# A fused attention, FFN and S4D layer on one core: order of VectorE and GpSimd work in the attention stage, and a last pass by row tiles

**Trace summary.** How to read it: one execution, slowest core, us unless ns; L and a number is a source line. 1 busy time by engine, 2 the same in 40 slices (tenths; PEclk the granted TensorE clock), 3 DMA queues, 4 the chain that set the end, 5 groups by cost and what they waited for, 6 DMA issues and landing times.

```text
span 129.0 us, 2086 instructions
## 1 busy us (share of the span) xinstructions
PE 116.4 (90%) x666; PEld 77.1 (60%) x666; DVE 96.1 (75%) x224; ACT 77.3 (60%) x146; POOL 87.9 (68%) x172
## 2 busy tenths in 40 slices
PE   5997979977999999999999999989999879999930
PEld 5885548536767858746559545557446456455720
DVE  0499999999965587758675899947899944956471
ACT  2235368627966466957955368865578774486700
POOL 2256899999999888983333578889978860049631
PEclk9999999999999999999999999999999999999999
DMA  3999900000000000000000000000000000002204
GB/s 95 304 315 365 329 28 3 5 0 0 0 3 0 3 5 0 0 0 0 0 0 5 0 0 0 0 3 5 0 0 3 0 0 5 0 0 81 81 0 163
DMA packets 5666, 5.80 MB, mean 45 GB/s; under 512 B 1124, under 2 KB 5144, under 8 KB 5656
## 3 DMA queue, kind: packets, MB, share of 16 engines
q1 hardware_dynamic: 4776, 5.65, 13.1%
q10 hardware_dynamic: 816, 0.02, 0.4%
q0 software_dynamic: 64, 0.02, 0.1%
HBM read 4.63 MB, written 1.05 MB: 44 GB/s over the span
## 4 chain that ended last, share of the span: by engine, by line
PE 53%; DVE 26%; POOL 9%; issue 5%; DMA 2%; ACT 2%; POOLq 0%; DVEq 0%; ACTq 0%
PE psum L1170 21%; PE psum L1185 11%; PE psum L1109 7%; PE psum L1084 5%; POOL rstd L283 4%; DVE stats L680 4%; DVE down_raw L769 3%; DVE grid L760 3%; PE psum L1049 3%; PE psum L1131 2%; DMA x_in<-in_x 2%; DVE grid L761 2%; PE psum L1097 2%; POOL f_tail L439 2%; ACT h_rows L547 2%
## 5 line engine op out<-in xcount | busy, mean ns | idle before, releaser
L439 POOL TENSOR_TENSOR f_tail<-fused,f_head 128x512 f16<-128x512 f32 x12 | 14.3, 1189 | 15.7 <-ACT f_head L600 15.6
L595 ACT ACTIVATE gated<-psum,scales 128x512 f32<-128x512 f32 x24 | 16.4, 682 | 13.4 <-PE psum L1170 13.3
L1185 PE MATMUL psum<-down,f_head 128*128 128x256 bf16 x96 | 22.0, 273 | 0.5 <-POOL f_tail L439 0.5
L932 DVE SCALAR_TENSOR_TENSOR fused<-psum,up_scales_fit,gated 128x512 f32<-128x512 f32 x24 | 17.6, 738 | 5.9 <-PE psum L1170 3.6
L1185 PE MATMUL psum<-down,f_tail 128*128 128x256 bf16 x96 | 22.0, 272 | 0.0
L600 ACT ACTIVATE f_head<-fused 128x512 f16<-128x512 f32 x24 | 14.9, 621 | 2.5 <-DVE fused L932 2.4
L939 DVE TENSOR_TENSOR f_tail<-fused,f_head 128x512 f16<-128x512 f32 x12 | 8.7, 727 | 10.3 <-ACT f_head L600 10.3
L283 POOL TENSOR_TENSOR rstd<-var_eps,neg_half 128x2 f32<-128x2 f32 x16 | 13.1, 820 | 2.4
L1170 PE MATMUL psum<-h_head,up 128*128 128x512 f16 x48 | 14.3, 379 | 0.0
L1170 PE MATMUL psum<-h_tail,up 128*128 128x512 f16 x48 | 14.3, 379 | 0.0
L1170 PE MATMUL psum<-h_tail,gate 128*128 128x512 f16 x48 | 14.3, 379 | 0.0
(11 more groups left out here) (167 smaller groups left out, 260.0 us busy)
## 6 DMA issues: line engine op xcount, KB each, us to landing
x_in<-in_x SPq DMA_DIRECT2D x4, 256.0 KB, 4.5
out<-x_in SPq DMA_DIRECT2D x4, 256.0 KB, 2.1
qkv_sb<-in_qkv SPq DMA_DIRECT2D x3, 256.0 KB, 4.3
gate_raw<-in_gate_w SPq DMA_DIRECT2D x1, 768.0 KB, 6.4
up_raw<-in_up_w SPq DMA_DIRECT2D x1, 768.0 KB, 8.2
down_raw<-in_down_w SPq DMA_DIRECT2D x1, 768.0 KB, 9.9
wo_sb<-in_o_proj SPq DMA_DIRECT2D x1, 256.0 KB, 5.3
down_scale_all<-in_down_scale SPq DMA_DIRECT2D x1, 128.0 KB, 9.8
```

The lines of the kernel that those rows point to most:

```text
L439: pool.tensor_tensor(f_tail[:, m, :], fused[:, m % FUSED, :], f_head[:, m, :], ALU.subtract).then_inc(f_tail_by_pool, 1)
L595: act.activation(gated[:, m % 2, :], psum[:, BANK_GATE[m % 2], :], ACT.Silu, scale=gate_scales[:, m:m + 1]).then_inc(gated_ready, 1)
L932: dve.scalar_tensor_tensor(out=fused[:, m % FUSED, :], in0=psum[:, BANK_UP[m % 2], :], scalar=up_scales_fit[:, m:m + 1], in1=gated[:, m % ...
L1185: last = pe.matmul(column(BANK_DOWN[t // 2], H * (t % 2), H), part[:, m, t * P:t * P + P], down16[:, m, :], start=(m == 0 and t % 2 == 0 a ...
```

**Old kernel.**

| | before |
|---|---|
| median of 3 runs | 130.63 us (130.6 to 130.78) |
| the profiled execution's own time | 130.82 us |
| its span | 129.0 us |
| PE busy | 116.4 us (90%) |
| DVE busy | 96.1 us (75%) |
| POOL busy | 87.9 us (68%) |
| ACT busy | 77.3 us (60%) |
| chain that ended last: PE / DVE / POOL | 53% / 26% / 9% |
| TensorE clock granted | full in all 40 slices |

**Task.**

```python
x = x + attn(layernorm(x))
x = x + ffn(layernorm(x))     # silu(h @ Wg * sg) * (h @ Wu * su) @ Wd * sd
x = x + s4d(layernorm(x))     # two taps per channel: t = 0 and t = 1
x = x + ffn(layernorm(x))
```

**Change tried.** In the attention stage, DVE no longer runs the weight work in one stretch. `weight_grid` is split into `grid_begin` and `grid_end`, `lift_down` and `lower_down` into halves, and `v_half`, `row_max` and `g_chunk` stand between the pieces. The four row statistics of batch entry 1 go through POOL in one call, ACT copies `wvo` before `g_part(0)`, and the checks of the largest weight move into the first FFN pass, after m = 1, 3 and 4. POOL makes the power `bound` and the normed rows' scales earlier, and most of the taps later; the taps are spread after m = 4 instead of m = 1, into another bank. In the last FFN pass the last column tile is worked in two halves, the last two tiles of `down` go row tile by row tile, each row tile into a bank of its own, and the last store is split in two, one half issued by ACT.

```diff
         out_tiles = out.rearrange("b (t p) h -> p (b t) h", p=P)
         tile_of = [(b, t) for b in range(B) for t in range(T)]
+        BANK_LAST = BANK_DOWN + BANK_H
+
+        def down_columns(n, t):
+            if n == 2 * B - 1:
+                return psum[:, BANK_LAST[t], 0:H]
+            return psum[:, BANK_DOWN[t // 2], H * (t % 2):H * (t % 2) + H]
+
+        HALVES = (slice(0, S // 2), slice(S // 2, S))
+
+        def parts_of(n, m):
+            return enumerate(HALVES) if n == 2 * B - 1 and m == M - 1 else [(0, slice(0, S))]
+
         block = ctx.enter_context(nc.Block())
@@ -245,11 +257,12 @@
                 sp.wait_ge(x4_by_pool, k + 2)
                 store(slice(k, k + 2))
-            for t in (0, 2):
-                sp.wait_ge(x4_by_pool, T + t // 2 + 1)
-                sp.wait_ge(x4_by_dve, t // 2 + 1)
-                store(slice(T + t, T + t + 2))
-            sp.wait_ge(out_stored, 16 * (K // 2))
+            sp.wait_ge(x4_by_pool, T + 1)
+            sp.wait_ge(x4_by_dve, 1)
+            store(slice(T, T + 2))
+            sp.wait_ge(x4_by_pool, T + 2)
+            store(slice(T + 2, T + 3))
+            sp.wait_ge(out_stored, 16 * (K // 2 + 1))
         @block.gpsimd
         def _(pool):
@@ -412,26 +425,25 @@
             for k in range(0, T, 2):
                 inverse_std(0, k, 2, twice=True)
             constants()
-            for k in range(T, K, 2):
-                inverse_std(0, k, 2, twice=True, negative_mean=True)
+            inverse_std(0, T, T, twice=True, negative_mean=True)
             round_weight(0, gate16, gate_up_ready)
             x_plus_scales()
             angle_squares()
             round_weight(1, up16, gate_up_ready)
+            inverse_std(1, 0, 2, negative_mean=True)
             taps_begin()
-            inverse_std(1, 0, 2, negative_mean=True)
-            taps_middle()
             pool.wait_ge(bound_squared, 1)
             pool.tensor_tensor(bound[:, 4, :], bound[:, 3, :], pos_half[:], ALU.pow).then_inc(bound_ready, 1)
             inverse_std(1, 2, 2, negative_mean=True)
-            taps_end()
             pool.wait_ge(fit_ready, 1)
-            pool.wait_ge(down_rounded, 1)
+            pool.wait_ge(down_rounded, 2)
             for m in range(M):
                 pool.tensor_scalar(down16[:, m, :], down_q[:, m, :], bound[:, 6, m:m + 1], 1.0, ALU.mult,
                                    ALU.mult).then_inc(down_ready, 1)
             inverse_std(1, T, 2, negative_mean=True)
+            taps_middle()
             inverse_std(1, T + 2, 2, negative_mean=True)
+            taps_end()
             def tail(n, m):
@@ -516,9 +528,9 @@
                 act.wait_ge(shift_ready[0], k - T + 1)
                 act.activation(normed[:, k, :], x_in[:, k, :], ACT.Identity, scale=rstd[:, 0, k:k + 1],
                                bias=neg_mean_rstd[:, 0, k:k + 1]).then_inc(z_by_act, 1)
-            g_part(0)
             act.wait_ge(wvo_made, 1)
             act.activation(wvo[:].rearrange("p c n -> p (c n)"), psum[:, BANK_WVO, :], ACT.Copy).then_inc(wvo_ready, 1)
+            g_part(0)
             xn_chunk(1)
             act.wait_ge(trig_in, 1)
...
             def copy_taps():
                 act.wait_ge(taps_spread, 1)
-                act.activation(taps_all[:].rearrange("p k h -> p (k h)"), psum[:, BANK_DOWN[1], :],
+                act.activation(taps_all[:].rearrange("p k h -> p (k h)"), psum[:, BANK_H[0], :],
                                ACT.Copy).then_inc(taps_loaded, 1)
@@ -622,8 +635,6 @@
                 gate(n, 0)
                 gate(n, 1)
                 head(n, 0)
-                if n == 0:
-                    copy_taps()
                 gate(n, 2)
                 head(n, 1)
                 if n == 0:
@@ -644,19 +655,24 @@
                     for k in (T + 2, T + 3):
                         normalise(1, k, x1)
                 gate(n, 4)
+                if n == 3:
+                    put_mean_back(T)
+                    put_mean_back(T + 2)
                 head(n, 3)
                 if n in (1, 2):
                     normalise(3, tiles[0], x3)
                     normalise(3, tiles[1], x3)
+                if n == 0:
+                    copy_taps()
                 gate(n, 5)
                 head(n, 4)
                 if n in (1, 2):
                     normalise(3, tiles[2], x3)
                     normalise(3, tiles[3], x3)
-                if n == 3:
-                    put_mean_back(T)
-                    put_mean_back(T + 2)
                 head(n, 5)
+
+            act.wait_ge(x4_by_dve, 2)
+            act.dma_start(out_tiles[:, K - 1, :], x4[:, K - 1, :]).then_inc(out_stored, 16)
         @block.vector
         def _(dve):
@@ -858,20 +878,21 @@
             first_stats(T + 2)
             exp_times_dt()
             reduce_angle()
-            weight_grid(0)
+            grid_begin(0)
+            grid_end(0)
             g_chunk(0)
-            weight_grid(1)
+            grid_begin(1)
             xn_chunk(1)
-            weight_grid(2)
-            lift_down()
+            grid_end(1)
+            grid_begin(2)
+            v_half(0)
             row_max(0)
-            v_half(0)
-            lower_down()
+            grid_end(2)
+            row_max(1)
+            lift_down(0)
             g_chunk(1)
-            row_max(1)
-            dve.wait_ge(gate_up_ready, 1)
-            largest_weight(0)
-            magnitude()
+            lift_down(1)
+            lower_down(0)
             v_half(1)
             for k in range(2, K):
                 row_max(k)
@@ -881,17 +902,21 @@
                 if k == K - 1:
                     fit_powers()
                 attention_out(k - 2)
+                if k == 4:
+                    lower_down(1)
+                    magnitude()
             attention_out(K - 2)
             h_tails(0)
             attention_out(K - 1)
             dve.wait_ge(down_scale_loaded, 16)
...
             def ffn_scale(j):
                 k, t = j % K, j % T
-                dve.wait_ge(down_made, j // 2 + 1)
-                dve.tensor_tensor(scaled_down[:, k, :], psum[:, BANK_DOWN[t // 2], H * (t % 2):H * (t % 2) + H],
-                                  down_scale_all[:], ALU.mult).then_inc(down_read, 1)
+                dve.wait_ge(down_made, j // 2 + 1 if j < 3 * T else 3 * T // 2 + j % T + 1)
+                dve.tensor_tensor(scaled_down[:, k, :], down_columns(j // T, t), down_scale_all[:], ALU.mult).then_inc(down_read, 1)
             def x2_stats(tiles):
@@ -929,15 +954,17 @@
                 if m - FUSED in POOL_TAILS[n]:
                     dve.wait_ge(f_tail_by_pool, M // 2 * n + POOL_TAILS[n].index(m - FUSED) + 1)
-                dve.scalar_tensor_tensor(out=fused[:, m % FUSED, :], in0=psum[:, BANK_UP[m % 2], :],
-                                         scalar=up_scales_fit[:, m:m + 1], in1=gated[:, m % 2, :],
-                                         op0=ALU.mult, op1=ALU.mult).then_inc(fused_ready, 1)
+                for _, cols in parts_of(n, m):
+                    dve.scalar_tensor_tensor(out=fused[:, m % FUSED, cols], in0=psum[:, BANK_UP[m % 2], cols],
+                                             scalar=up_scales_fit[:, m:m + 1], in1=gated[:, m % 2, cols],
+                                             op0=ALU.mult, op1=ALU.mult).then_inc(fused_ready, 1)
             def tail(n, m):
@@ -977,12 +1004,8 @@
                         tail(n, 0)
                     if m in DVE_TAILS[n] and (n == 0 or m > 0):
                         tail(n, m)
-                    if n == 0 and m == 1:
-                        dve.wait_ge(gate_up_ready, 2)
-                        largest_weight(1)
-                    if n == 0 and m == 3:
-                        dve.wait_ge(down_rounded, 1)
-                        largest_weight(2)
+                    if n == 0 and m in POOL_TAILS[0]:
+                        largest_weight(POOL_TAILS[0].index(m))
@@ -992,10 +1015,12 @@
                 dve.scalar_tensor_tensor(out=x4[:, k, :], in0=scaled_down[:, k, :], scalar=mean_var[:, 2, k, 0:1],
                                          in1=x3[:, k, :], op0=ALU.add, op1=ALU.add).then_inc(x4_by_dve, 1)
-            for t in (1, 3):
-                ffn_scale(3 * T + t - 1)
+            for t in (0, 1):
                 ffn_scale(3 * T + t)
-                add_x3(t)
+            add_x3(1)
+            for t in (2, 3):
+                ffn_scale(3 * T + t)
+            add_x3(3)
         @block.tensor
         def _(pe):
@@ -1171,30 +1196,30 @@
                                              start=(part is h_head and c == 0), stop=(part is h_tail and c == C - 1))
                     last.then_inc(made, 1)
-            def down(n, m):
+            def down(n, m, tiles=range(T)):
+                later = 1 if n == 2 * B - 1 and m == M - 1 and tiles[0] >= T // 2 else 0
                 if m in POOL_TAILS[n]:
```

(85 more changed lines are left out.)

**Predicted.** PE was taken as nearly always busy in the attention stage and bound by GpSimd's tail at the end; 130.6 - 2.4 (attention) + 0.2 (first FFN pass) - 1.0 (end) = 127.4 us, range 126.2 to 129.2.

**After the run.**

| | before | changed |
|---|---|---|
| median | 130.70 us (130.6 to 131.06, 4 runs) | 127.16 us (126.97 to 127.41, 4 runs) |
| the profiled execution's own time | 130.82 us | 127.35 us |
| its span | 129.0 us | 125.6 us |
| chain that ended last: PE / DVE / POOL | 53% / 26% / 9% | 66% / 11% / 10% |

A forecast was written before the change was run, and what follows sets the result against it.

The forecast's parts named there:

- From there on PE (TensorE) has little idle time until the FFN, so the gain should stay.: Attention stage after the third exponential: TensorE is nearly always busy up to the FFN, so the 2.4 us kept should last.
- 131.3 us for that case: First FFN pass: GpSimd's long queue delays its tails and second-pass rows over 3.5 us, PE stands; slower had chance 0.05.
- PE waits for the copy of v.: Attention stage, first transposed probabilities: 1.70 us wait for v's copy, behind the 3.85 us lifting on VectorE, goes away.
- The v projection, 1.0 us earlier.: Attention stage: one GpSimd call for four statistics and wvo copied first start it at about 18.3 instead of 19.32 us.
- Of these 2.7 us I keep 2.4: Attention stage: of 2.7 us, 2.4 stay, as ScalarE's third exponential follows four additions that wait for GpSimd's scales.
- 1.7 + 1.0 - 0.3: Attention stage: wait for v gone, plus earlier v projection, less a reduction for ScalarE's additions; 2.4 us kept.
- The third maximum over the weights, 0.2 us.: First FFN pass: VectorE gets a third maximum of 1.74 us between the last products, charged at 0.2 us.
- The end, 1.0 us.: Last FFN pass: row tiles finish one by one, VectorE scales the first at about 122.4 instead of 123.42 us; 1.0 us off.

**Why the prediction was right.**

The forecast was 127.4 us, from 130.6 - 2.4 (attention stage) + 0.2 (first FFN pass) - 1.0 (end); measured were 127.16 us. The total held. One necessary condition was left out of the argument, and two terms inside the first one were off.

**The main cause.** VectorE's weight work no longer stands in front of both the copy of v and the first row maximum, and GpSimd no longer makes the taps in front of the normed rows' scales. Either alone gained nothing: the kernel before with the copy of v and the first row maximum moved ahead of the lifting took 131.18 us against 130.88, with GpSimd's order alone (scales and power ahead of most of the taps, the taps spread later) 130.76 against 130.91, and with both 129.34 us against 130.91. TensorE's wait of 1.70 us at the first transposed probabilities hid a wait for GpSimd 22 us later that had no slack. In the kernel before (timeline of all engines), ScalarE already waits there for GpSimd's scales of the normed rows and starts 0.03 us after they are done, and TensorE's weight load waits for ScalarE:

```profile
50.89 0.20 POOL L291 TENSOR_TENSOR neg_mean_rstd<-mean_rstd,rstd 128x2 f32<-128x2 f32 x1
...
51.12 1.09 ACT L547 ACTIVATE h_rows<-x,neg_mean_rstd,rstd 128x256 f32<-128x256 f32 x2 [0.38 <-POOL neg_mean_rstd L291]
...
52.27 0.42 PEld L1131 LDWEIGHTS psum<-ident,h_rows 128*128 128x128 f32 x4 [0.29 <-ACT h_rows L547]
```

With only the first wait removed TensorE stood 1.59 us there instead. Of the 3.5 us that the change gained, the two orders together are about 1.6 us and the new end about 1.1 us; most of the rest is an earlier v projection and an earlier second row maximum.

The steps of the forecast one by one. "The distance" of the attention stage is that from the start of the first g projection to the first FFN matmul, 42.84 us before and 40.23 us in the changed kernel.

- **"From there on PE (TensorE) has little idle time until the FFN, so the gain should stay."** This is the step that was missing a condition. Little idle time says that TensorE is busy at today's pace; it doesn't say how much sooner the others could deliver. The gain stayed because of GpSimd's new order (scales and the power ahead of most of the taps), which the forecast for this stage didn't count among the conditions. VectorE's part of the change alone, without it, took 133.57 us against 130.88. The forecast saw GpSimd's queue only as a danger in the first FFN pass, and no such delay came there. (Its 131.3 us for that case need 3.9 us of delay; the 3.5 us that it names give 127.4 + 3.5 = 130.9.)
- **"PE waits for the copy of v."** True by the row and not the whole. With the copy alone moved, the wait stayed at 1.51 us and was put down to the exponential, because the row maximum stood behind the same lifting. The change moved both, as the forecast said that it does.
- **The v projection, 1.0 us earlier.** Mis-sized: it came 0.53 us nearer to the g projection (7.05 against 7.58 us). GpSimd's one call for four statistics ended at 16.46 us: its power took 1.04 us and its last multiplication 0.80 us, where one of 0.20 us stands elsewhere. The term comes from GpSimd's single call and ScalarE's order together, since from the first g projection to the v projection it is 7.53 to 7.58 us in each of the kernels with neither; the two were not tried apart.
- **"Of these 2.7 us I keep 2.4", for ScalarE's additions.** The size was near (the distance shrank by 2.61 us), the reason did not hold. The forecast took 0.3 us off because ScalarE runs the third exponential only after four additions that start when GpSimd has their scales. GpSimd's scales for these additions did hardly move (done at 32.05 us before, at 31.92 us after), but before ScalarE reached the additions only at 33.60 us; now it waits for GpSimd and starts at 31.96 us. TensorE doesn't wait for it, neither at the second row tile's output (35.27 us) nor at the third transposed probabilities (36.18 us). The 2.61 us are other parts than the forecast's 1.7 + 1.0 - 0.3: 0.53 us up to the v projection, 1.88 us from there to the third scores, nothing to the seventh, and 0.20 us after them.
- **The third maximum over the weights, 0.2 us.** It cost nothing measurable: the distance from the first FFN matmul to the last silu is 64.83 us in both kernels.
- **The end, 1.0 us.** It gave 0.8 us in the computation and 0.3 us in the last store, where 0.1 us was mentioned and left out. With the end put back the changed kernel took 128.35 us, about 1.1 us more by the ratios to before (0.9807 and 0.9725). VectorE's first scaling still waits for TensorE to finish the first row tile, at 120.32 us, and the 3.0 us behind it are as long as before (123.42 to 126.42). The forecast had that scaling 0.5 us behind the moment at which GpSimd's tail releases TensorE; it came 0.71 us behind it (119.61 to 120.32 us), in part because TensorE waited another 0.17 us there, for VectorE's tail of the first half of the last column tile.

So the total is nearer than its terms, and that is partly luck: the v projection gave 0.5 us less than forecast and the computation at the end 0.2 us less; the other stretches of the attention stage, the first FFN pass and the last store gave more. Together they make 2.6 + 1.1 = 3.7 us; between the two spans lie 3.4 us, as the first g projection began 0.31 us later in the changed kernel's trace.

What remains of the attention stage's 2.61 us beyond the 1.79 us that the distance shrank with v, the first maximum and GpSimd's order moved is 0.50 us at the v projection (7.55 against 7.05 us) and 0.33 us between the third and the seventh scores (11.63 against 11.30 us). The trace of the kernel with those three moved (TensorE's timeline below) shows where the 0.33 us go. The second row maximum still stands behind lifting and lowering there (32.13 us), so ScalarE's second exponential waits 2.93 us for it and the four additions start only at 33.68 us. TensorE then stands at the output of the second row tile:

```profile
36.63 1.13 PE L1109 MATMUL psum<-v_rows,probs_cols 128*128 128x256 f32 x4 [0.26 <-ACT probs_cols L563]
```

In the changed kernel the second maximum starts at 28.07 us, ahead of the lifting, and this wait is gone. So the wait behind ScalarE's additions that the forecast reckoned with does exist, where the second maximum is late. No kernel moved the second maximum alone, so that it is enough for the 0.33 us is not shown.

**What to carry to other kernels.**

When a wait on the bound engine is taken away, look at the next one behind it before counting the gain: take for each engine the time between its delivery and its use, and see which of them is shorter than the gain. Here it was 0.03 us on GpSimd, and nearly the whole gain went back there until GpSimd's order was changed too. Where several results are needed together, a row names only the last, and moving that one alone moves nothing if another stands behind the same block. And a queue that waits for another engine in its middle (the taps for the reciprocals) should have nothing urgent behind it: with VectorE's part alone, GpSimd stood 1.56 us in front of the taps and TensorE 2.94 us for the scales behind them.

**What the runs showed of the hardware.**

VectorE and GpSimd lengthened each other's operations when both worked on large tiles in SBUF. A small power on GpSimd did not lengthen VectorE's, but was lengthened itself when it began second. In the trace of before, a half of the lifting of the down weights (128x768, two inputs) took 1.91 to 2.02 us beside GpSimd's rounding pieces, which took 1.98 us instead of 1.27. A half of the lowering took 0.94 us with GpSimd already in a power. In the changed kernel, GpSimd's multiplication of four columns began at 15.66 us and ended at 16.46 us, 0.07 us behind the end of VectorE's grid operation on 1536 elements (15.44 to 16.39 us), in the timeline of all engines:

```profile
15.44 0.95 DVE L776 TENSOR_SCALAR grid<-gate_raw 128x1536 uint32<-128x1536 uint32 x1
...
15.66 0.80 POOL L304 TENSOR_TENSOR neg_mean_rstd<-mean_rstd,rstd 128x4 f32<-128x4 f32 x1
```

The power of 128x8 took 1.66 us in the changed kernel, where it began ahead of the first half of the lifting, and 2.36 us in the kernel before with v and the first maximum moved, where it began 0.11 us behind the start of the lowering. The timelines of all engines, first the changed kernel's:

```profile
28.13 1.66 POOL L396 TENSOR_TENSOR rstd<-var_eps,neg_half 128x8 f32<-128x8 f32 x1
28.41 0.95 DVE L789 TENSOR_TENSOR down_raw<-down_raw,grid 128x768 f32<-128x768 f32 x1
```

```profile
29.30 1.83 DVE L775 TENSOR_TENSOR down_raw<-down_raw,grid 128x768 f32<-128x768 f32 x2
29.41 2.36 POOL L383 TENSOR_TENSOR rstd<-var_eps,neg_half 128x8 f32<-128x8 f32 x1
```

The Trainium skill, SBUF — State Buffer, section "Who interferes with whom", says that GpSimd shares a port pair with VectorE, that a VectorE instruction with two SBUF inputs, or in a two-port mode (which a tensor_scalar can enter), contends for it with a GpSimd instruction that reads SBUF, and that the one that comes second is blocked until the first is through. By that rule the multiplication agrees with its number, and so do the lifting beside the rounding and the power that began second. The power that began first doesn't: the first half of the lifting in the changed kernel (28.41 us, 0.95 us long) ran at full speed inside it. The measurement decides: in these runs a small power that began first didn't hold VectorE up.

The lifting thus cost half as much where it didn't stand beside the rounding: its two halves together took 1.90 us in the changed kernel and 3.85 us before.
